# Splitting normalised features without a shift, with new engine orders, in a four-layer graph network

### What does this kernel compute?

```python
# x (32, 512, 256), adj (32, 512, 512) symmetric
# layer 0
h = relu(layernorm(x))
A = adj + eye; dis = A.sum(-1) ** -0.5
A_hat = dis[:, :, None] * A * dis[:, None, :]
out = A_hat @ (h @ W.T + b)
out = (out - mean) * rsqrt(var + eps) * bn_w + bn_b   # mean, var over all 32 * 512 rows
x = x + relu(out) + res_weight * h
# layers 1, 2, 3: attention, aggregation with an MLP, attention over edges; each graph by itself
```

### Which lines change?

The four engines' orders in the first pass are new, the features are no longer centred, and the normalised features have two buffers that take turns. The high part is one copy and the low part one subtraction per graph, of 128 x 1024 each. The sums of the weights that put the shift back, with their waits, are gone; the wait for the first weights moves to the first linear product. The chain of scales on GpSimd is taken for graph n + 1 in iteration n, where it was n + 2, while the degree sum stays at n + 2.

```diff
-        c_hs = b_at[:, :, 0:D]
+        c_hs = [b_at[:, :, i * D:(i + 1) * D] for i in range(2)]
...
 def chain(g):            # GpSimd
+                if g - 2 in OWN_AT:
+                    pool.wait_ge(*own_h_ok.upto(OWN_AT.index(g - 2), 1))
-                nc.gpsimd.tensor_tensor(c_centre[:, par], c_dis[:, g % ABUF], h_shift[:, :], ALU.mult)
-            first_pass(pool, [(2, add_eye), (-1, keep_r), (2, spread), (2, chain)])
+            first_pass(pool, [(1, chain), (2, spread), (-1, keep_r), (3, add_eye)])
 def norm(g):             # ScalarE
-                if g > 0:
-                    act.wait_ge(*c_hs_low.upto(g, 0))
+                if g >= 2:
+                    act.wait_ge(*c_hs_low.upto(g - 1, 0))
 def hs_high(g):
-                for t in range(T):
-                    i = nc.scalar.activation(high[:, t, 0:D], c_hs[:, t, :], ACT.Identity, bias=c_centre[:, g % 2, t:t + 1])
-                i.then_inc(c_hs_high.sem, 1)
+                nc.scalar.activation(high[:, :, 0:D], c_hs[g % 2], ACT.Copy).then_inc(c_hs_high.sem, 1)
-            first_pass(act, [(-1, for_own(own_take(2))), (1, lambda g: at_high(g, 0)), (1, lambda g: at_high(g, 1)), (0, take_y(0)),
-                             (-1, for_own(own_take(3))), (1, norm), (0, take_y(1)), (1, hs_high), (0, take_y(2)),
-                             (0, for_own(own_take(0))), (0, take_y(3)), (0, for_own(own_take(1))), (1, for_own(own_norm))])
+            first_pass(act, [(1, norm), (1, hs_high), (0, take_y(1)), (0, take_y(2)), (0, for_own(own_take(0))),
+                             (1, for_own(own_norm)), (0, for_own(own_take(1))), (-1, for_own(own_take(3))),
+                             (2, lambda g: at_high(g, 0)), (2, lambda g: at_high(g, 1)), (0, take_y(3)),
+                             (1, take_y(0)), (0, for_own(own_take(2)))])
 def hs_low(g):           # VectorE
-                for t in range(T):
-                    i = nc.vector.scalar_tensor_tensor(out=low[:, t, 0:D], in0=c_hs[:, t, :], scalar=c_centre[:, g % 2, t:t + 1],
-                                                       in1=high[:, t, 0:D].bitcast(f32), op0=ALU.add, op1=ALU.subtract)
-                i.then_inc(c_hs_low.sem, 1)
+                nc.vector.tensor_tensor(low[:, :, 0:D], c_hs[g % 2], high[:, :, 0:D].bitcast(f32),
+                                        ALU.subtract).then_inc(c_hs_low.sem, 1)
-            first_pass(dve, [(2, c_stats), (1, lambda g: at_low(g, 0)), (1, lambda g: at_low(g, 1)), (2, pair_sums), (2, column_sums), (2, c_mean_var), (-1, for_own(own_o(0))), (1, hs_low), (-1, for_own(own_o(1))), (2, degrees), (1, for_own(residual)), (1, w0_rest)])
+            first_pass(dve, [(-2, for_own(own_o(0))), (2, column_sums), (1, lambda g: at_low(g, 0)),
+                             (1, lambda g: at_low(g, 1)), (0, for_own(residual)), (2, c_mean_var),
+                             (-2, for_own(own_o(1))), (2, degrees), (1, hs_low), (3, pair_sums), (3, c_stats)])
 TensorE
-            first_pass(pe, [(-1, for_own(own_turn(2))), (0, aggregate(0)), (0, aggregate(1)), (-1, add_gram(2)),
-                            (-1, for_own(own_turn(3))), (0, aggregate(2)), (-1, add_gram(3)), (-1, for_own(own_linear(0))),
-                            (0, aggregate(3)), (-1, for_own(own_linear(1))), (0, for_own(own_turn(0))), (0, add_gram(0)),
-                            (0, for_own(own_turn(1))), (0, add_gram(1)), (1, bias_shift), (2, degree_sum)])
+            first_pass(pe, [(0, aggregate(2)), (2, degree_sum), (-1, add_gram(2)), (-1, add_gram(3)),
+                            (0, for_own(own_turn(0))), (0, aggregate(3)), (0, for_own(own_turn(1))),
+                            (0, add_gram(0)), (0, add_gram(1)), (0, for_own(own_turn(2))),
+                            (-1, for_own(own_linear(0))), (1, aggregate(0)), (1, aggregate(1)),
+                            (0, for_own(own_turn(3))), (-1, for_own(own_linear(1)))])
```

More of the change, by code:

```diff
@@ L37 @@
 ABUF = 3
-H_SHIFT = 0.4
 BN_VAR = 11
@@ L185, in gnn_stack @@
         idle_s = sb("idle_s", P, 1)
-        h_shift = sb("h_shift", P, T)
         sel3 = sb("sel3", P, H3, P, dt=f32r)
@@ L311, in gnn_stack @@
         c_base, c_root = columns(2, T), columns(2, T)
-        c_no_edge, c_edge, c_minus_mean, c_scale, c_shift, c_centre, own_shift = (columns(T) for _ in range(7))
+        c_no_edge, c_edge, c_minus_mean, c_scale, c_shift, own_shift = (columns(T) for _ in range(6))
         c_dis = columns(2 * T)[:, :, :].rearrange("p z (a t) -> p (z a) t", t=T)
@@ L336, in gnn_stack @@
         w_raw = signal("w_raw", 3 + K, 16)
-        consts = signal("consts", 12)
+        consts = signal("consts", 11)
         late = signal("late", 8)
@@ L363, in gnn_stack @@
         r_ok = signal("r_ok")
-        bias_sum = signal("bias_sum")
-        bias_ok = signal("bias_ok", 2)
         own_h_ok = signal("own_h_ok")
@@ L635, in _ @@
             i.then_inc(consts.sem, 1)
-            nc.gpsimd.memset(h_shift[:, :], -H_SHIFT).then_inc(consts.sem, 1)
-            pool.wait_ge(consts.sem, 11)
+            pool.wait_ge(consts.sem, 10)
             nc.gpsimd.affine_select(out=ident[:, :], in_=ident[:, :], compare_op=ALU.not_equal, fill=1.0, base=0,
                                     pattern=[[-1, P]], channel_multiplier=1).then_inc(consts.sem, 1)
-            pool.wait_ge(consts.sem, 12)
+            pool.wait_ge(consts.sem, 11)
             def late_consts():
@@ L804, in norm @@
                 act.wait_ge(*c_chain_ok.upto(g, 1))
-                if g > 0:
-                    act.wait_ge(*c_hs_low.upto(g, 0))
+                if g >= 2:
+                    act.wait_ge(*c_hs_low.upto(g - 1, 0))
                 for t in range(T):
-                    i = nc.scalar.activation(c_hs[:, t, :], c_x[g % ABUF][:, t, :], ACT.Relu, bias=c_shift[:, g % 2, t:t + 1],
+                    i = nc.scalar.activation(c_hs[g % 2][:, t, :], c_x[g % ABUF][:, t, :], ACT.Relu, bias=c_shift[:, g % 2, t:t + 1],
                                              scale=c_scale[:, g % 2, t:t + 1])
@@ L812, in own_norm @@
             def own_norm(o, g):
+                act.wait_ge(*c_chain_ok.upto(g, 1))
                 if o > 0:
@@ L837, in f @@
                         act.wait_ge(*y_used.upto(g - 2, t + 1))
-                        if t == 0:
-                            act.wait_ge(*r_ok.upto(g - 1, 0))
+                        act.wait_ge(*r_ok.upto(g - 1, 0))
                     nc.scalar.activation(y_s[:, g % 2, t, 0:D + 1], agg_sum[t][:, 0:D + 1], ACT.Copy,
@@ L1015, in _ @@
         def _(dve):
-            dve.wait_ge(consts.sem, 12)
+            dve.wait_ge(consts.sem, 11)
             def stats(s, g, src):
@@ L1482, in _ @@
         def _(pe):
-            pe.wait_ge(consts.sem, 12)
+            pe.wait_ge(consts.sem, 11)
             def flip(dst, src, k):
@@ L1547, in f @@
                         pe.wait_ge(*own_o_ok.upto(o, 0))
-                    else:
-                        pe.wait_ge(bias_ok.sem, 2)
                     for k in range(K):
@@ L1558, in f @@
                     if q == 0:
+                        if o == 0:
+                            pe.wait_ge(w_first.sem, 4 * 16)
                         pe.wait_ge(*own_taken.upto(o, T))
```

### What did one profiled run look like?

How to read it: one execution, slowest core, us unless ns; L and a number is a source line. 1 busy time by engine, 2 the same in 40 slices (tenths; PEclk the granted TensorE clock), 3 DMA queues, 4 the chain that set the end, 5 groups by cost and what they waited for, 6 DMA issues and landing times.

```text
span 954.1 us, 13769 instructions; the slowest of 8 cores (943.1 to 954.1 us)
## 1 busy us (share of the span) xinstructions
PE 836.5 (88%) x4923; PEld 680.6 (71%) x4923; DVE 647.7 (68%) x1275; ACT 472.5 (50%) x842; POOL 344.8 (36%) x438
## 2 busy tenths in 40 slices
PE   0899999999899999198798959987999899999997
PEld 0899999999899998075365535754677566878867
DVE  3667787787878773658756586877498659645435
ACT  2566786686768664011641447243860476144120
POOL 3435444544554451402501374024630067015010
PEclk9899999999999999599989988998999899999999
DMA  7448864446446421053007010710018000200000
GB/s 217 153 155 238 238 177 155 134 155 198 157 133 199 159 85 45 23 126 74 0 18 182 1 44 1 155 46 22 1 28 196 21 1 1 67 1 1 23 0 23
DMA packets 55427, 87.08 MB, mean 91 GB/s; under 512 B 4896, under 2 KB 26272, under 8 KB 55360
## 3 DMA queue, kind: packets, MB, share of 16 engines
q1 hardware_dynamic: 55360, 86.21, 31.4%
HBM read 67.25 MB, written 6.29 MB: 77 GB/s over the span
## 4 chain that ended last, share of the span: by engine, by line
PE 69%; DVE 16%; issue 6%; ACT 4%; POOL 3%; SPq 1%; DMA 1%; DVEq 0%; POOLq 0%; ACTq 0%
PE pair L1524 20%; PE bank L1778 6%; PE obank L1535 6%; PE bank L1845 4%; PE obank L1704 4%; PE pair L1499 4%; PE bank L1499 3%; PE bank L1535 3%; PE bank L1509 3%; PE bank L1858 3%; DVE minus_max L1286 3%; DVE pT L1275 2%; PE bank L1734 2%; PE pair L1690 2%; PE bank L1564 1%
## 5 line engine op out<-in xcount | busy, mean ns | idle before, releaser
L758 POOL TENSOR_TENSOR pT<-pT,node_edge 128x1024 f32<-128x1024 f32 x32 | 75.1, 2356 | 138.5 <-ACT pT L870 138.4
L1524 PE MATMUL pair<-w_room,k_parts 128*128 128x258 f32 x768 | 110.4, 299 | 10.9 <-issue 10.9
L1524 PE MATMUL pair<-wqkv_s,q_parts 128*128 128x258 f32 x768 | 106.5, 293 | 6.5 <-issue 6.5
L1524 PEld LDWEIGHTS pair<-w_room,k_parts 128*128 128x128 f32 x768 | 101.4, 200 | 12.2 <-issue 11.7
L1524 PEld LDWEIGHTS pair<-wqkv_s,q_parts 128*128 128x128 f32 x768 | 98.2, 194 | 7.0 <-issue 7.0
L870 ACT ACTIVATE pT<-pair 128x1024 f32<-128x1024 f32 x64 | 64.2, 1025 | 68.5 <-PE pair L1690 49.2
L808 ACT ACTIVATE b_at<-hid,diag 128x256 f32<-128x256 f32 x128 | 66.5, 591 | 57.9 <-POOL diag L717 57.9
L1286 DVE TENSOR_REDUCE minus_max<-pair 128x2 f32<-128x1024 f32 x64 | 75.6, 1217 | 18.7 <-PE pair L1665 18.5
L663 POOL TENSOR_TENSOR diag<-diag,minus_half 128x8 f32<-128x8 f32 x32 | 54.6, 1706 | 92.8 <-DVE diag L1057 92.8
L1704 PE MATMUL obank<-pT,v 128*64 128x512 f32 x256 | 66.6, 648 | 22.9 <-DVE pT L1275 18.4
L840 ACT ACTIVATE y_s<-pair,diag 128x257 f32<-128x257 f32 x128 | 57.5, 466 | 47.5 <-PE pair L1524 47.5
(11 more groups left out here) (234 smaller groups left out, 1754.0 us busy)
## 6 DMA issues: line engine op xcount, KB each, us to landing
pT<-in_adjT SPq DMA_DIRECT2D x44, 512.0 KB, 5.2
hid<-in_x SPq DMA_DIRECT2D x32, 512.0 KB, 5.2
p3T<-in_adjT SPq DMA_DIRECT2D x20, 512.0 KB, 5.2
a_at<-in_adjT SPq DMA_DIRECT2D x8, 512.0 KB, 5.1
b_at<-in_adjT SPq DMA_DIRECT2D x8, 512.0 KB, 5.2
k_parts<-high_parts SPq DMA_DIRECT2D x32, 128.0 KB, 2.5
q_parts<-high_parts SPq DMA_DIRECT2D x32, 128.0 KB, 5.5
x_res<-hid SPq DMA_DIRECT2D x4, 512.0 KB, 5.7
```

The lines of the kernel that those rows point to most:

```text
L758: nc.gpsimd.tensor_tensor(half, half, node_edge[:, 0:2, :], ALU.mult).then_inc(a_masked[0].sem, 1)
L1524: i = nc.tensor.matmul(agg_sum[t], c_parts[g % 2][:, a, k, t * P:(t + 1) * P], c_hs_parts[g % 2][:, b, k, :], start=k == 0 and n == 0, sto ...
```

### How long did it take before?

| | |
|---|---|
| Measured time, median (lowest to highest) | 955.7 us (953.18 to 988.85) |
| Span of the profiled execution, slowest core | 954.1 us |
| Spans of the 8 cores in it | 943.1 to 954.1 us |
| TensorE matmul busy | 836.5 us, 88% |
| VectorE / ScalarE / GpSimd busy | 68% / 50% / 36% |
| First pass on that core | about 0 to 374 us |
| TensorE busy, 160 to 200 us | 37.59 of 40 us |
| VectorE, ScalarE, GpSimd busy, 160 to 200 us | 31.19, 27.70, 19.77 us |
| Adjacency of a graph: high part (2 copies, L800), low part (2 subtractions, L1064) | 2.00 us, 2.34 us |
| Features of a graph: high part (4 operations, L829), low part (4 operations, L1072) | 1.69 us, 1.67 us |
| TensorE's weight loads for one graph, without the gap | 240.15 to 249.56 us |

### What was expected?

The prediction took TensorE, waiting for the features' low part in a loop over two periods, to pace the statistics pass. From 955.7 us it subtracted 17 for the pass and 8 for the start: about 931 us, range 921 to 945.

### Did it help?

The kernel now needs 3.7% less time.

The kernel after takes 918.62 us (median of 4 runs, 916.72 to 921.21) against 954.44 us before; the ratio is 0.963, with a 95% interval of 0.9601 to 0.9659. That is 35.8 us less, and the prediction had 931 us with a range of 921 to 945: the direction was right and the size too small. (Where the highest time of a kernel lies far above the others, that run was disturbed, and the ratios leave it out.)

The account below looks back on a forecast made before the run.

Parts of the forecast that it names:

- TensorE waits for the features, and its own work sets the pace once they are early: Statistics pass: TensorE waits for the features' low part; ready about 2 us early, its own 9.4 us a graph sets the period.
- closes over two periods: Statistics pass: the chain from degree sum to low part and aggregation closes through the degree sum two graphs on.
- what frees normalising: Statistics pass: the change was said to free normalising from the previous graph's low part; no separate size given.
- most of a period behind its degree sum: Scales chain: a graph was to have nearly a whole period between its degree sum and its power.
- both as causes: Statistics pass: earlier chain and single 1024-column operations (subtraction 1.17 us against 1.67, copy 1.00 against 1.69) together ready the features early.
- The first mis-sized term: Statistics pass: 17 us saved, from gaps before aggregations totalling 18.7 us in 21 places.
- 0.74: Statistics pass: gap in us just before a graph's first aggregation, within a period of 10.15 us.
- said to gain little: Statistics pass, graphs with a written output: little gain, as their transposes and linear products already fill the gap.
- The second mis-sized term: Kernel start: 8 us saved, from an earlier first aggregation and some 3 us less in the first handovers.
- near 25: Kernel start: without the bias sums of 3.4 us, the first aggregation starts near 25 us instead of 30.10.
- The second pass: After the statistics pass: said to be untouched, with no saving counted.
- The rival: Statistics pass: later draining of the fourth sum stops TensorE about a microsecond per graph, giving 960 us; no separate chance given.

### Why was the prediction wrong?

- **The main cause.** The statistics pass was paced by a loop of three engines without TensorE: low part of the features on VectorE, degrees behind it in VectorE's order, power and scales on GpSimd, normalising and high part on ScalarE, low part again. It took 10.15 us a graph, where TensorE's own work is 9.34. Both halves of the change open it: VectorE's new order, and the shorter split. After it TensorE is busy 40.00 of 40 us, and from graph 2 to graph 31 the pass takes 284.7 us instead of 305.7 on the mean of the cores (306.5 on the slowest). That is 21 of the 35.8 us; 11.7 are won before graph 2.
- **Right: TensorE waits for the features, and its own work sets the pace once they are early.** The prediction put them 2 us early and TensorE's work at 9.4 us; the trace shows 2.3 us and 9.34.
- **Wrong: the loop.** The prediction said that it closes over two periods, through the aggregation and the degree sum two graphs on. That loop exists, but it came second: in the trace of before TensorE's degree sum ended 0.5 us before VectorE took up the degrees (249.65 and 250.14), as the low part stood ahead of them. Alone it would have given about 9.9 us a graph, an estimate from these rows (20.30 - 0.49 us for two graphs). With the features' high part made by one copy, 0.65 us shorter, the shift at zero for it and everything else as before, the period fell by 0.54 us, not by half of 0.65, and the kernel took 935.89 us.
- **Wrong: what frees normalising.** The prediction had the second feature buffer free it from the previous low part. That wait never was the last: before, the low part ended at 240.08 and the next normalising began at 244.31, behind power and scales; after, the low part ends at 233.11 and the next normalising begins at 237.57. The degrees stand ahead of the low part in VectorE's new order, and so the power starts beside the low part (231.98 and 231.89) and not behind it (240.43, where the low part ended at 240.08). The buffer was not run alone. The power doesn't get most of a period behind its degree sum either, as was predicted: it starts 0.5 us after it (231.50 and 231.98). The new orders also make the identity and the pair sums one graph ahead, so that TensorE's earlier degree sum finds its column sums ready: with the degree sum and the degrees earlier, but these where they were, TensorE waited 2.95 us for them at a graph of the core's own and the kernel took 953.44 us.
- **Not seen: either half is enough.** With the new split and the old orders the kernel took 924.43 us, with the old split and the new orders 920.73, with both 918.62. The prediction named both as causes and didn't ask whether they add; from graph 2 on they all take the same 284.7 us.
- **The first mis-sized term: 17 us for the pass, where the trace shows 21.8 on the slowest core and 21.0 on the mean.** Three parts were too small. A plain graph gives 0.81 us and not 0.74. The graphs around one of the core's own, which were said to gain little, gain too: eight graphs take 79.05 us (205.96 to 285.01) instead of 84.60 (229.80 to 314.40); four plain ones give 4 x 0.81 of those 5.55, and the four around an own graph the other 2.3. And the clock: before, it fell twice in this stretch of the slowest core (0.70 in 154 to 157 us and 0.64 in 325 to 328), and each fall cost 1.0 us (the eight graphs around the first took 85.64 us, against 84.60); after, it is 1.00 in every stretch from 40 to 320 us.
- **The second mis-sized term: 8 us for the start, where the traces show 11.7 up to graph 2, on the mean of the cores.** With the weight sums left out alone, graph 2 starts 5.8 us earlier and the kernel takes 6.5 us less. The rest comes with the new split and orders, which the prediction gave no part in the start: graph 2 starts at 51.68 us without the sums alone, at 50.43 with the new split and the old orders, at 47.61 with the old split and the new orders, and at 45.84 with both. The prediction's start at "near 25" was 25.53.
- **The second pass.** It was forecast unchanged. On the mean of the 8 cores the span fell by 35.5 us (947.6 to 912.2), 32.9 of them up to the end of the first pass (371.3 to 338.4). The other 2.5 lie in the second pass, which took 572.6 to 580.2 us on the cores before and 570.1 to 576.5 after; that is within the spread of the cores, and no run explains it.
- **The rival didn't come.** The prediction feared that draining the fourth sum later would stop TensorE for about a microsecond a graph. The sum is drained behind both copies of the adjacency now, and TensorE has no wait between 40 and 320 us.

### What carries over to other kernels?

When the busiest engine shows a short gap in every period, follow the waited-for data back until the chain meets itself, through the orders of the engines too and not only through data: here the link was one in-order list that put the degrees behind the low part. Such a loop sets the period until the next limit is longer, another loop or the busiest engine's own work: of 0.65 us cut from one step here, 0.54 came through and then the loop through TensorE took over. Beyond the last limit nothing pays, so two cures don't add. The slack of a loop that isn't the slowest can be read off the rows before anything is changed (here 0.5 us). Moving one producer earlier without what it needs can turn one wait into a longer one, and the lower clock behind it adds to the price. And where the cores start at different times, compare the same core or the mean of all, not the slowest of each run.

### What did the runs show of the hardware?

**A small operation of GpSimd takes as long as VectorE lets it.** The power on 8 columns takes 1.65 us in the middle of the pass before (median 1647 ns). After, it starts 0.09 us behind a subtraction of VectorE (231.98 and 231.89), and takes 2.63. With the old split and the new orders it started ahead of VectorE's low part (232.61 and 232.85), and took 1.65. All 26 and 27 of them in 60 to 330 us (count, then minimum, median and maximum in ns), before and after, with the product of the scales behind it in the order:

```profile
L663 POOL TENSOR_TENSOR diag<-diag,minus_half x26: 1646/1647/1649, 60.0 to 325.0; 128x8 f32<-128x8 f32 x26
...
L714 POOL TENSOR_TENSOR diag<-diag x26: 193/1056/1061, 62.5 to 327.5; 128x4 f32<-128x4 f32 x26
```
```profile
L658 POOL TENSOR_TENSOR diag<-diag,minus_half x27: 1640/2632/2707, 64.6 to 320.4; 128x8 f32<-128x8 f32 x27
...
L711 POOL TENSOR_TENSOR diag<-diag x27: 198/199/201, 67.6 to 323.4; 128x4 f32<-128x4 f32 x27
```

The product on 4 columns took 1.06 us before, beside VectorE's subtraction for the adjacency, and 0.20 after, and the product ahead of it fell from 0.60 to 0.20, so 1.3 us of the loop of 10.15 were of this kind (0.86 + 0.40). The power's extra microsecond after costs nothing, as there are 2.3 us to spare. The Trainium skill, "SBUF — State Buffer", section "Who interferes with whom", says that a VectorE instruction with two inputs in SBUF contends with a GpSimd instruction that reads SBUF, over a shared pair of ports that is an exclusive lock. The trace agrees for the product before: it began at 242.92 and ended at 243.98, and VectorE's two subtractions, begun at 241.58, took 2.34 us and ended at 243.92.

**Short waits cost twice.** The clock of TensorE before, around the second graph's start, and after at the same stage. Each row is a stretch and its length, then busy time of TensorE, its weight loads, VectorE, ScalarE and GpSimd, the granted clock, the DMA share and GB/s:

```profile
40.00:44.00 4.00, 2.55 (x15) 2.52 (x16) 1.86 (x7) 2.06 (x6) 0.35 (x2) 0.82 0.88 317
44.00:48.00 4.00, 4.00 (x20) 4.00 (x20) 3.78 (x9) 2.76 (x4) 3.38 (x3) 0.50 0.00 0
48.00:52.00 4.00, 4.00 (x28) 3.92 (x27) 2.35 (x7) 1.54 (x4) 1.90 (x5) 0.83 0.58 186
```
```profile
34.00:38.00 4.00, 4.00 (x33) 3.89 (x32) 2.18 (x2) 2.75 (x5) 3.14 (x4) 1.00 0.95 270
```

Before, TensorE was busy 2.55 of 4 us, with a clock of 0.82, and the clock then stood at 0.50, its lower level of 1.2 GHz, for the next 4 us: 24 matmuls took 5.47 us instead of 3.15. After, it had no such wait there, and the clock is 1.00 from 34 to 46 us. On all 8 cores the clock in 40 to 80 us is 0.91 to 0.96 before and 1.00 after. The single waits of TensorE before, between 39.5 and 44 us, were of about 2 us or less.
